# Every eleventh chunk's rows pulled from SBUF by TensorE instead of gathered from HBM

### What does this kernel compute?

```python
def _rgcn_layer(x, W, self_w, b, src, dst, edge_type, num_nodes):
    xW = jnp.einsum('ni,rio->rno', x, W)                 # 8 relations
    msg = xW[edge_type, src]
    agg = jax.ops.segment_sum(msg, dst, num_segments=num_nodes)
    return agg + x @ self_w + b
...
h = jax.nn.relu(_rgcn_layer(x, W1, self_w1, b1, src, dst, edge_type, N_NODES))
out = _rgcn_layer(h, W2, self_w2, b2, src, dst, edge_type, N_NODES)
...
x = x + gnn(layernorm(x))
x = x + ffn(layernorm(x))      # top 2 of 8 experts, gelu, layer norm
```

### What does the change do?

Chunks 11, 22, ..., 319 (29 of 333 in each layer) are no longer gathered by a DMA. The node table also lies in SBUF, as 20 tiles of 128 rows, and TensorE picks the chunk's 128 rows out of it: for each tile a matrix product of a transposed one-hot (128 nodes x 128 edges) with the tile's rows (128 x 512), summed over the 20 tiles in one PSUM bank. TensorE first spreads the chunk's source numbers over all partitions with one small product; VectorE makes the one-hots, four tiles at a time, by comparing them with node numbers; TensorE does four tiles in each of five steps, ahead of that step's chunk products; ScalarE copies the bank into the ring slot. The bank is taken from the two that the weight products alternated between, so these now have one, and a copy in the second layer's end moves to another bank (`phi`). The core of the diff:

```diff
-        plin = [ctx.enter_context(nc.psum_tensor(f"plin{i}", [P, 512], F32)) for i in range(2)]
+        plin = ctx.enter_context(nc.psum_tensor("plin", [P, 512], F32))
+        pull = ctx.enter_context(nc.psum_tensor("pull", [P, 512], F32))
...
+PERIOD = 11
+PEC = list(range(11, NCH - 12, PERIOD))
+NPE = len(PEC)
+SRCAT = [OB * ((c - 7) // OB) - 1 for c in PEC]
+HOTB = 4
+HOTN = NT // HOTB
+HOTS = 8
+HOTAT = [[c + 1 + j for j in range(HOTN)] for c in SRCAT]
+PULLAT = [[c + 2 + j for j in range(HOTN)] for c in SRCAT]
+PUTAT = [c - 1 for c in PEC]
...
# GpSimd
                     for c in range(NCH):
+                        if c in PEC:
+                            continue
                         g = L * NCH + c
...
# ScalarE, at the start of a step in PUTAT
+            def put_rows(L, i):
+                g = L * NCH + PEC[i]
+                eng.wait_ge(hot_used, HOTN * (L * NPE + i + 1))
+                if g >= GR:
+                    eng.wait_ge(chunk_mm, g - GR + 1)
+                eng.activation(gath[g % GR], pull[:, :], ACT.Copy).then_inc(rows_put, 1)
...
# TensorE
+            def spread_src(L, i):
+                n = L * NPE + i
+                if n > 0:
+                    eng.wait_ge(hot_ready, HOTN * n)
+                eng.wait_ge(onehot_ready, L * NBAT + min(SRCAT[i] // OB + NOB, NBAT))
+                eng.matmul(psrc, ident16[0:NPE, i:i + 1].to_broadcast([NPE, P]), srcrow[0:NPE, :],
+                           start=True, stop=True).then_inc(src_full, 1)
+
+            def pull_rows(L, i, j):
+                rows = ln_rows if L == 0 else h_rows
+                n = HOTN * (L * NPE + i) + j
+                eng.wait_ge(hot_ready, n + 1)
+                if j == 0 and n > 0:
+                    eng.wait_ge(rows_put, L * NPE + i)
+                for b in range(HOTB * j, HOTB * (j + 1)):
+                    m = rows_of(b)
+                    ins = eng.matmul(pull[:, :], hots[0:m, n % HOTS, b % HOTB, :], rows[0:m, b, :], start=(b == 0),
+                                     stop=(b == NT - 1))
+                ins.then_inc(hot_used, 1)
...
-                            if 2 <= T < NT + 2:
-                                eng.wait_ge(h_lo, T - 1)
-                            elif T >= NT + 2:
-                                eng.wait_ge(tail, TAIL_N * (t - 2) + 1)
-                                eng.wait_ge(xh_lo, t - 1)
+                            if 1 <= T <= NT:
+                                eng.wait_ge(h_lo, T)
+                            elif T > NT:
+                                eng.wait_ge(tail, TAIL_N * (t - 1) + 1)
...
+                        if c in SRCAT:
+                            i = at(SRCAT, c)
+                            spread_src(L, i)
+                        for i in range(NPE):
+                            if c in PULLAT[i]:
+                                pull_rows(L, i, at(PULLAT[i], c))
                         if c < NCH:
...
-                            eng.wait_ge(gathered[s], 16 * (g // GR + 1))
+                            if c in PEC:
+                                eng.wait_ge(rows_put, L * NPE + PEC.index(c) + 1)
+                            else:
+                                eng.wait_ge(gathered[s], fetched(g))
...
# VectorE, behind the step's add
+            def one_hot_rows(L, i, j):
+                n = HOTN * (L * NPE + i) + j
+                if n >= HOTS:
+                    eng.wait_ge(hot_used, n - HOTS + 1)
+                if j == 0:
+                    eng.wait_ge(src_full, L * NPE + i + 1)
+                eng.tensor_tensor(hots[:, n % HOTS, :, :],
+                                  psrc.rearrange("p (a e) -> p a e", a=1).to_broadcast([P, HOTB, EC]),
+                                  nodes[:, HOTB * j:HOTB * (j + 1)].rearrange("p (b a) -> p b a", a=1).to_broadcast(
+                                      [P, HOTB, EC]), ALU.is_equal).then_inc(hot_ready, 1)
```

More of the change, by code:

```diff
@@ L49 @@
 NOB = 3
+NBAT = -(-NCH // OB)
 GC = 16
@@ L96, with fast_use, fetched @@
 CONV2 = [SPLITAT[3 + i // 3] + 6 + 3 * (i % 3) for i in range(CONV)]
-PTR_SELF = [(SELFAT[_t], "self", _t) for _t in range(NT)]
-PTR_BOTH = sorted(PTR_SELF + [(XFAT[_t], "xf", _t) for _t in range(NT)])
+PERIOD = 11
[8 more added lines that the diff above has]
+PUTAT = [c - 1 for c in PEC]
+SHIFT = 1250.0
+PTR_USES = [sorted([(SELFAT[_t], "self", _t) for _t in range(NT)] + (
+    [(XFAT[_t], "xf", _t) for _t in range(NT)] if _L else [])) for _L in range(2)]
 def at(table, c):
     return table.index(c) if c in table else None
[L105 to L110, removed]
+def fast_use(L, step, kind, i):
+    return L * len(PTR_USES[0]) + PTR_USES[L].index((step, kind, i))
 def fast_earlier(use):
-    earlier = [kind for _, kind, _ in PTR_BOTH[:max(use - NT, 0)]]
-    return min(use, NT) + earlier.count("self"), earlier.count("xf")
+    earlier = [kind for _, kind, _ in (PTR_USES[0] + PTR_USES[1])[:use]]
+    return earlier.count("self"), earlier.count("xf")
+def fetched(g):
+    return 16 * sum(1 for k in range(g % GR, g + 1, GR) if k % NCH not in PEC)
 def general_self_use(L, t):
@@ L162, in program @@
         base_row = sb("base_row", [1, ROWS * P], I32)
-        gb = sb("gb", [1, 2, D])
+        nodes = sb("nodes", [P, NT])
+        srcrow = sb("srcrow", [P, EC], F16)
+        hots = sb("hots", [P, HOTS, HOTB, EC], F16)
         gb16 = sb("gb16", [1, 2, 2, D], F16)
@@ L169, in program @@
         colsum = sb("colsum", [P, KT, 2, NT])
+        gb = selfT[0:1, :, :, :].rearrange("p a k n -> p (a k n)").bitcast(F32).rearrange("p (l d) -> p l d", l=2)
+        src_i = xh[:, 0, 0:2 * EC].bitcast(I32)
+        nodes_i = xh[:, 1, 0:2 * NT].bitcast(I32)
         gath = [ring[:, i * 2 * D:(i + 1) * 2 * D] for i in range(GR)]
@@ L186, in program @@
         pattern = ppat[:, 0:SC]
+        psrc = ppat[:, P:P + EC]
         pbase = phi
         banks4 = [*pchunk, ppat]
-        ybank = [*plin, ptr, phi]
+        ybank = [plin, pull, ptr, phi]
         edges_in = [sem(f"edges_in{a}") for a in range(3)]
@@ L237, in program @@
         tail = sem("tail")
-        xf_copy = sem("xf_copy")
+        src_in = sem("src_in")
+        src_ready = sem("src_ready")
+        src_full = sem("src_full")
+        hot_ready = sem("hot_ready")
+        hot_used = sem("hot_used")
+        rows_put = sem("rows_put")
         xh_hi = sem("xh_hi")
@@ L398, in _ @@
                     load_x(eng, 3)
+            first = (PEC[0] - PERIOD + 1) * EC
+            eng.dma_start(src_i[0:NPE, :], src[first:first + PERIOD * EC * NPE].rearrange(
+                "(i e) -> i e", e=PERIOD * EC)[:, (PERIOD - 1) * EC:PERIOD * EC]).then_inc(src_in, 16)
             for L in range(2):
@@ L477, in _ @@
             eng.iota(chunk_i[:, :], pattern=[[P, ROWS]], base=0, channel_multiplier=1).then_inc(consts, 1)
+            eng.iota(nodes_i[:, :], pattern=[[P, NT]], base=-int(SHIFT), channel_multiplier=1).then_inc(consts, 1)
             eng.wait_ge(consts, 1)
@@ L618, in relu_rows @@
                 m = rows_of(t)
-                acc = plin[t % 2]
+                acc = plin
                 eng.wait_ge(lin_done, t + 1)
@@ L630, in xf_high @@
                 if t < NT - 2:
-                    eng.activation(plin[t % 2][0:m, D:2 * D], xfr[0:m, t, :], ACT.Copy).then_inc(xf_copy, 1)
+                    take_phi(xh_lo, t + 1)
+                    eng.activation(phi[0:m, 0:D], xfr[0:m, t, :], ACT.Copy).then_inc(phi_full, 1)
                 eng.activation(xh[0:m, t % 2, 0:D], xfr[0:m, t, :], ACT.Copy).then_inc(xh_hi, 1)
@@ L648, in _ @@
                     for c in range(STEPS):
+                        if c in PUTAT:
+                            put_rows(L, at(PUTAT, c))
                         if L == 0 and c in CONV1:
@@ L654, in _ @@
                             t = at(SELFAT, c)
-                            keep_self(L, t, fast_self_use(L, t))
+                            keep_self(L, t, fast_use(L, c, "self", t))
                         if c in SPLITAT:
@@ L672, in _ @@
                             t = at(XFAT, c)
-                            keep_xfT(t, fast_xf_use(t))
+                            keep_xfT(t, fast_use(1, c, "xf", t))
             with eng.Else():
@@ L729, in _ @@
         def _(eng):
-            eng.wait_ge(consts, 4)
+            eng.wait_ge(consts, 5)
             eng.wait_ge(rows_ready, 1)
@@ L738, in _ @@
             for j in range(ROWS):
-                ins = eng.transpose(plin[0][0:1, j * P:(j + 1) * P], emin[:, j:j + 1], ident[:, :])
+                ins = eng.transpose(plin[0:1, j * P:(j + 1) * P], emin[:, j:j + 1], ident[:, :])
             ins.then_inc(rows_turned, 1)
@@ L743, in _ @@
             eng.wait_ge(edges_ready, 1)
+            eng.wait_ge(src_ready, 2)
             bad = eng.value_load(order_bad, min_val=0, max_val=1)
@@ L765, in products @@
                 b = T % 2
-                acc = plin[b][0:m, 0:D]
+                acc = plin[0:m, 0:D]
                 for k in range(k0, k1):
@@ L812, in _ @@
```

(38 more changed lines are left out.)

### What did one profiled run look like?

One profiled execution on the slowest core, in us unless ns is written; L12 is line 12 of the kernel. 1 busy time (PEld: TensorE's weight loads), 2 busy tenths in 40 slices (PEclk: granted clock), 3 DMA queues, 4 the chain that ended last, 5 costly groups with the idle time before them and its releaser, 6 DMA issues.

```text
span 1052.3 us, 17595 instructions
## 1 busy us (share of the span) xinstructions
PE 684.7 (65%) x5881; PEld 487.0 (46%) x5881; DVE 623.3 (59%) x1668; ACT 400.3 (38%) x709; POOL 720.0 (68%) x769
## 2 busy tenths in 40 slices
PE   0137666776667666773666776667666776759995
PEld 0025544554445444552444554445544554526675
DVE  6656465654455555542466665666666666549896
ACT  5344245533333333322234443344334432355540
POOL 4477777777777777745777777777777777128670
PEclk9998876687667877786576678667776687769998
DMA  4654334333433333322333333333333333120001
GB/s 127 220 170 133 111 110 115 111 111 111 116 111 110 111 114 110 109 74 74 106 105 104 105 106 105 106 106 106 106 106 105 106 106 106 28 93 1 21 26 53
DMA packets 51564, 106.65 MB, mean 101 GB/s; under 512 B 11981, under 2 KB 30156, under 8 KB 51468
## 3 DMA queue, kind: packets, MB, share of 16 engines
q0 software_dynamic: 31968, 87.34, 29.0%
q1 hardware_dynamic: 17972, 16.60, 4.9%
q10 hardware_dynamic: 1528, 1.51, 0.4%
HBM read 97.72 MB, written 7.68 MB: 100 GB/s over the span
## 4 chain that ended last, share of the span: by engine, by line
POOL 33%; PE 28%; DMA 19%; issue 13%; DVE 5%; SPq 1%; ACT 0%; DVEq 0%; POOLq 0%
POOL ring L514 33%; PE plin L791 10%; DMA ring<-lnx,idx 10%; DMA ring<-h,idx 7%; PE pchunk L820 5%; PE plin L784 3%; PE pchunk L886 3%; PE plin L903 2%; PE plin L779 1%; PE phi L903 1%; PE ptr L903 1%; PE ppat L886 1%; DMA xs<-in_x 1%; DMA ring<-in_L_ffn_b 1%; DVE ln_cols L949 1%
## 5 line engine op out<-in xcount | busy, mean ns | idle before, releaser
L820 PE MATMUL pchunk<-onehot,ring 128*128 128x96 f16 x2664 | 280.4, 242 | 302.2 <-DMA ring<-lnx,idx 151.5
L1115 DVE TENSOR_TENSOR agg<-agg,pchunk 128x192 f32 x666 | 235.1, 353 | 303.3 <-PE pchunk L820 273.6
L514 POOL DMA_INDIRECT ring<-h,idx x333 | 317.2, 953 | 121.0 <-issue 89.0
L514 POOL DMA_INDIRECT ring<-lnx,idx x333 | 317.4, 953 | 109.4 <-issue 81.7
L820 PEld LDWEIGHTS pchunk<-onehot,ring 128*128 128x128 f16 x2664 | 188.3, 115 | 406.8 <-DMA ring<-lnx,idx 198.1
L791 PE MATMUL plin<-W,stage 128*128 128x256 f16 (+1 forms) x1920 | 296.8, 300 | 0.0
L791 PEld LDWEIGHTS plin<-W,stage 128*128 128x128 f16 (+1 forms) x1920 | 194.9, 109 | 30.9
L1045 DVE TENSOR_TENSOR stage<-phi,stage 128x512 f16<-128x512 f32 x152 | 104.7, 689 | 60.2 <-ACT phi L605 58.6
L605 ACT ACTIVATE phi<-agg 128x512 f32<-128x512 f32 x152 | 90.0, 592 | 97.7 <-DVE stage L1045 97.7
L600 ACT ACTIVATE stage<-agg 128x1024 f16<-128x1024 f32 (+1 forms) x80 | 82.2, 1030 | 41.1 <-DVE agg L1115 41.1
L593 ACT ACTIVATE selfT<-ptr 128x512 f16<-128x512 f32 (+1 forms) x40 | 23.4, 586 | 192.5 <-PE ptr L759 192.5
(11 more groups left out here) (159 smaller groups left out, 572.4 us busy)
## 6 DMA issues: line engine op xcount, KB each, us to landing
ring<-lnx,idx POOLq DMA_INDIRECT x333, 2.8
ring<-h,idx POOLq DMA_INDIRECT x333, 2.8
turned<-in_L_gnn_W SPq DMA_DIRECT2D x2, 2048.0 KB, 10.2
h<-h_rows SPq DMA_DIRECT2D x19, 128.0 KB
out_rows<-ring SPq DMA_DIRECT2D x19, 128.0 KB, 2.5
lnx<-ln_rows SPq DMA_DIRECT2D x2, 1024.0 KB
xs<-in_x ACTq DMA_DIRECT2D x2, 512.0 KB, 5.1
xs<-in_x SPq DMA_DIRECT2D x2, 512.0 KB, 9.1
```

Of the source, the lines that this page charges most:

```text
L514: eng.indirect_dma_start(out=gath[g % GR], out_offset=None, in_=table[L][:, :], in_offset=bass.IndirectOffsetOnAxis(ap=idx[:, c:c + 1], ax ...
L820: ins = eng.matmul(pchunk[g % SR][:, h * SC:(h + 1) * SC], gath[s][:, part * D + h * P:part * D + (h + 1) * P], hot, start=(part == 0), st ...
L1115: eng.tensor_tensor(to, to, pchunk[g % SR][:, 0:KT * SC].rearrange("p (h r n) -> p h r n", h=KT, r=R), ALU.add).then_inc(chunk_add, 1)
```

### How long did it take before?

| | before |
|---|---|
| time, median of 3 | 1055.09 us (1054.22 to 1055.29) |
| profiled execution, its own time | 1054.14 us |
| span in the trace | 1052.3 us |
| GpSimd (POOL) busy | 720.0 us, 68% |
| TensorE (PE) busy | 684.7 us, 65% |
| VectorE (DVE) busy | 623.3 us, 59% |
| ScalarE (ACT) busy | 400.3 us, 38% |
| mean granted TensorE clock | 0.780 |

### What did the forecast say?

GpSimd's pace nearly bounds the first layer, VectorE the second. With waits, eleven chunks take 13.1 and 13.8 us: 21 us saved and about nothing, plus 2 us at layer ends, giving 1036 us, range 1002 to 1075.

### What happened to the run time?

Change in run time: +40.7%.

The change made the kernel 41% slower: 1484.65 us, median of 4 (1483.93 to 1485.48), against 1055.19 us before (median of 4); ratio 1.4072, 95% interval 1.4048 to 1.4097. The span of the profiled execution went from 1052.3 to 1482.2 us.

What follows compares the result with a forecast made beforehand.

Steps and rivals of the forecast that it cites:

- 0.5 us a period for waits: Both gather stages: waits added per eleven chunks for three near-equal engines with three chunk banks, giving 13.1 and 13.8 us.
- What GpSimd sets and what is saved: Gather stages: indirect DMAs set the pace, 1.257 us a chunk; eleven chunks fall from 13.83 to 12.57 us, at most 73 us.
- TensorE's added work: Twenty pulls per eleven chunks add 4.3 to 8.5 us to 9.2 us occupied; near 12 us expected in all.
- the fast rate: TensorE's quicker product speed, 0.65 us for six products of 256 columns; expected to hold mostly, twenty pulls adding 4.3 us.
- the slow rate: TensorE's lower product speed, 0.85 us for four products of 256 columns; twenty pulls would add 8.5 us.
- VectorE's added work: Five one-hot comparisons at 689 ns add 3.4 us per eleven chunks: 12.1 us first layer, 13.5 us second, bound there.
- The slow way that was named: Slow pulls before chunk products leave VectorE waiting: 14.4 us per eleven chunks, both layers, 1088 us; slower had chance 0.32.
- the ring: Follow-up theory, not forecast: pull, chunk products, add and next one-hot run in series, 2.35 or 3.36 us a turn.

### Why was the prediction wrong?

The prediction said 1036 us (1002 to 1075), faster with a chance of 0.60; the kernel took 1484.65 us.

**The main cause is a dependency, not an amount of work.** A one-hot is made behind the add of the step just before its pull, the add waits for that step's chunk products, and these stand behind the pull before. Pull, products, add and one-hot so run one after the other. From one of a chunk's five pulls to the next, 232 times, this took 2.85 us on average (mostly near 2.35 or near 3.36 us) instead of 1.257 us a step. With the same work on every engine but no pull waiting for its own one-hot, the kernel took 1114.39 us, 370 us less; with the one-hot two steps ahead of its pull instead of one, 1171.73 us, 313 us less. The Trainium skill, "PSUM — Partial Sum Buffer", section "Engine vs sequencer instructions", calls the VectorE and ScalarE queues strict first in, first out and lets matrix products start and complete in program order; the trace agrees, since in the chain of waits each one-hot comes right behind the add ahead of it, as at 406.18 us behind an add of 405.84 to 406.18 us.

**The step that failed** is the way the sum was put together. The prediction worked out for each engine how long it is needed for eleven chunks (12.57, 12 to 13.5 and about 12 us), took the largest, and added 0.5 us a period for waits, on the ground of three chunk banks between the engines. The banks let TensorE run up to three chunks ahead of VectorE, but the new wait, for a one-hot made one step before, takes that lead away in five steps of eleven. Measured, eleven chunks took 20.3 and 20.7 us, 7.7 and 7.2 us above the longest need of an engine (12.57 us and 13.5 us), where 0.5 us had been added. TensorE's waits for one-hots alone are 295.7 us, 5.1 us a period, and its own products took longer too: 14.2 us of a period in the first layer, against 11.5 us in the run with all pulls but only the first eight comparisons. The sum also has a slip that changes little: 13.5 us and 0.5 us make 14.0 us in the second layer and not 13.8, which would have made the forecast about 5 us longer. The diff had it in two lines: one-hots at `c + 1 + j`, pulls at `c + 2 + j` and in front of the products. The Trainium skill, "Perfetto Trace Analysis", section "Optimization Strategy", says to find the gaps on the engine and the semaphore that ends them; the trace agrees, for TensorE's 295.7 us of gaps before the pulls name the one-hots, while its busy share of 69% names nothing.

**What GpSimd sets and what is saved: right, but unused.** The gathers still took 953 ns, and ten of them at the 1.257 us of before make 12.57 us for eleven chunks, a pace that no run reached. After the change GpSimd stood 564 us waiting for ring slots.

**TensorE's added work: right in size only where TensorE did not wait for one-hots.** Near 12 us of occupied time for eleven chunks were expected, mostly at the fast rate. With all pulls but no comparisons the kernel took 1058.51 us at a mean granted clock of 0.926, and TensorE was busy 320.80 of 380 us in the first layer, 11.5 us of a period of 13.6. The pulls went into time in which TensorE had waited for gathers. In the change itself the clock was 0.796 and the busy time 14.2 us a period, so the slow rate stayed for much of the time. Not in the sum was TensorE's wait for ScalarE's copy of the pulled rows, 65 us in that run, about 1.1 us a pulled chunk, nor its wait for VectorE's adds, 31 us, 0.5 us a chunk. With the 11.5 us these make about 13.1 of the 13.6 us: even with free one-hots the change gained nothing. Whether it would gain with an earlier copy was not run.

**VectorE's added work: in the right place, too small in time.** The one-hot cost 683 ns, as read from an operation of the same size. The prediction had VectorE as the bound of the second layer only, near 13.8 us a period. With all comparisons made but none waited for, the periods were 14.1 and 14.9 us, and the kernel took 1114.39 us, 56 us more than without the comparisons. How that splits between VectorE's queue and the waits that it passes on was not tested.

**The slow way that was named,** pulls at TensorE's slow rate leaving VectorE to wait, 1088 us, had half of the ring: it let TensorE delay VectorE but not VectorE delay the next pull in turn. The slow rate is real, with pulls busy 413 us in the change and 315 us in the run without comparisons, but it is not the cause by itself: at the fast rate too a turn takes 2.35 us.

### What carries over to other kernels?

When two in-order engines hand work to each other in both directions, write down the cycle: what each handover waits for, and in whose queue that stands behind what. If the cycle closes within one step, as here, the step costs the sum of its parts and not the largest, however idle the engines look (TensorE 69% and VectorE 54% busy); it is opened by making the handed-over piece more steps ahead of its use (here from one step to two gave 313 us back, to five another 41). Slots for it are not enough: eight one-hot buffers were there, and the order of the queues kept them from being used.

### What did the hardware show that was not expected?

In the change, products with waits between them were also slower in themselves. In the stretch of its trace from 399 to 410 us, at a mean granted clock of 0.94, four pulls of 512 columns took 1.04 us. From the pull at 409.19 us on they took 1.89 us, and the window from 410 to 421 us had 0.50, the 1.2 GHz level. Ahead of the fall TensorE had stood 1.70 and 1.15 us before two pulls, and it went on standing 0.7 to 1.2 us before each. It was busy 7.28 us of the 11 us at 0.94, and 7.99 us of the 11 us at 0.50. Over the whole run the same 7,099 products kept TensorE busy 1018.6 us at a mean clock of 0.796, and 864.4 us at 0.897 where no pull waited for its one-hot. So of the 370 us between these two kernels 154 us are TensorE's longer work, and 215 us are its longer idle time.
